# Routed expert rows that carry their own weight: one plain sum over four rows in place of four weighted terms

## The chip, the cores and the metric

The kernel runs on one core of a Trainium2 chip. The metric is the device time of one execution in microseconds (us); before the change it is 1063.45 us, the median of 3 runs (1062.4 to 1063.65).

## The reference, cut to what matters

The input is 16 batches of 128 rows of width 256. A gated cross-attention comes first, then a block with causal self-attention (16 heads), and then, on the 2048 rows `x2`, a mixture of 16 experts of which each row uses 4, beside one shared expert:

```
probs = softmax(x2 @ gate_w.T);  top_w, top_i = top_k(probs, 4);  top_w /= sum(top_w)
act = silu(g) * u                            # g, u from x2 @ w1[e], 176 wide
down = act @ w2[e]                           # 256 wide
routed = sum over the 4 chosen experts of wfull[t, e] * down[t, e]
out = x + tanh(g_ffn) * (hid + routed + shared)
```

The gate `tanh(g_ffn)` is folded into the routing weights; `zfin` in the kernel holds everything of the result but the routed part.

## The kernel before, in words

Weights are kept in SBUF as two float16 halves (`whi`, `wlo`), so each product is three matmuls (lines 649 to 651). Groups of 4 batches go through cross-attention and self-attention; the order of the steps on each engine there is written out by hand in `ORDER`.

After the last group the mixture of experts runs in these stages:

1. **Routing.** For each group `r_soft` (VectorE) makes the probabilities, the top four, and for every row a destination in `y4` for each expert; these 16 words stand in the row behind its 256 words of data (`xdst` in `xrow`, RW halves to a row). `r_ranks` and `r_place` make the row's four positions in the table `xg`, sorted by expert, and the normalised weights, kept in SBUF as `wts`. `put` (GpSimd, line 1521) scatters the rows to `xg`, 16 indirect DMAs to a group. After the last group's ranks `pads` (line 471) fills up each expert's rows, 9 DMAs issued by SyncE and 7 by ScalarE. Around this stage the shared expert of groups 0 to 2 is computed: `s_gate_up` and `s_down` on TensorE, `s_gate` (tanh, line 1221) and `s_cut` (line 1228) on ScalarE, `s_mid` (lines 1738, 1746) and `s_add` (line 1764) on VectorE, and `s_lo` on GpSimd or VectorE. VectorE also makes the tables of tiles (`counts`, `experts`, `rows`).
2. **The loop over 40 pairs of tiles.** A tile is 128 rows of one expert. SyncE loads both tiles from `xg` (line 627). TensorE turns them (line 1057), multiplies (`gate_up`), turns the product (lines 1087, 1088) and multiplies again (`down_tile`). VectorE copies the turned tile (`take`, 2095), picks the destination of the tile's expert out of the 16 words (`select`, 2102 and 2106), writes it as an index (`index`, 2114), makes the product (`expert`, 2120 and 2122) and the low half (`lo_tile`, 2127). ScalarE does `tanh` (1389), `cut_tile` (1395) and `store` (1401), which copies the down product from PSUM. GpSimd sends the rows to `y4` (`send`, 1576).
3. **The combination.** When all rows lie in `y4`, SyncE loads them back, 16 DMAs of 512 KB (line 634), four rows of 256 to each token. ScalarE multiplies rows 0 and 3 by their weights in place (`ends`, 1235), GpSimd adds these two (`add_ends`, 1506), VectorE adds row 1 by its weight to `zfin` and row 2 by its weight to that (`mix`, 2147 and 2151), and GpSimd adds the two sums (`add_mid`, 1512). SyncE writes each batch out (line 638). The shared expert of group 3 runs at the same time (`SHL` is 3) and its steps stand between those of the first batches in the queues of ScalarE, GpSimd and VectorE; `s_add(SHL)` is needed for the last four batches.

A semaphore for a load (`yb_sem`) covers two batches at first, then four, and two again at the end.

Of the kernel before, what the change touches and what calls it, by code (L numbers as in the profile page):

```python
# [12 lines left out]
P = 128  # L13
NB, S, D = 16, 128, 256
KC = D // P
# [38 lines left out]
RW = 2 * D + 2 * NE  # L54
# [73 lines left out]
def build(nc, x, yT, wa, wall, cst, ident, identb, maskb, pad, xg, y4, zb, x1d, x2t, out):  # L128
    assert (WRES - NH * HW) % SMALL == 0 and sum(CUTS) == NH
    with ExitStack() as ctx:  # L130
        def sb(name, shape, dt):
            return ctx.enter_context(nc.sbuf_tensor(name, shape, dt))
# [47 lines left out]
        wts = sb("wts", [P, NB * TOPK], F32)  # L180
# [43 lines left out]
        xdst = xrow[:, :].rearrange("p (j c) -> p j c", j=GB)[:, :, D:D + NE]  # L224

# [110 lines left out]
        def wcol(w, off, n=P):  # L336
# [24 lines left out]
        xin = [halves(ATT + 544 * b, 544).rearrange("p (i c) -> p i c", i=2) for b in range(4)]  # L361
        xinw = [words(ATT + 544 * b, 544).rearrange("p (i c) -> p i c", i=2) for b in range(4)]
        xt = [halves(ATT + 2176 + 512 * b, 512).rearrange("p (l k t) -> p l k t", l=2, k=KC) for b in range(2)]
        m_t = [words(ATT + 3200 + 512 * b, 2 * EI).rearrange("p (i n) -> p i n", i=2) for b in range(2)]
# [4 lines left out]
        selw = [words(ATT + 4224 + 48 * b, 48) for b in range(2)]  # L369
        yb = ([whi[:, EX_TOP - 2048 * (n + 1):EX_TOP - 2048 * n].bitcast(F32) for n in range(8)] +  # L370
              [wlo[:, EX_TOP - 2048 * (n + 1):EX_TOP - 2048 * n].bitcast(F32) for n in range(8)])
        ob = [words(ATT + 256 * n, 256) for n in range(NB)]
# [73 lines left out]
        def yb_sem(b):  # L446

            return (0, 0, 1, 1, 2, 2, 2, 2, 3, 3, 3, 3, 4, 4, 5, 5)[b]

        def yb_full(b):  # L450

            return 64 if 4 <= b < 12 else 32
# [25 lines left out]
        def _(sp):  # L478
# [154 lines left out]
            for b in range(NB):  # L633
                sp.dma_start(yb[b], y4[b * S * TOPK:(b + 1) * S * TOPK, :].rearrange(  # L634
                    "(p k) d -> p (k d)", k=TOPK)).then_inc(sem(f"yb{yb_sem(b)}"), 16)
            for b in range(NB):
                sp.wait_ge(sem("mixed"), b + 1)
                sp.dma_start(out[b], ob[b]).then_inc(sem("out_done"), 16)
            sp.wait_ge(*seen("out_done", 16 * (NG - 1 + NB)))
# [490 lines left out]
        def _(act):  # L1130
# [99 lines left out]
            def ends(b):  # L1230

                act.wait_ge(sem(f"yb{yb_sem(b)}"), yb_full(b))
                for k in (0, TOPK - 1):
                    c = slice(k * D, (k + 1) * D)
                    last = A(yb[b][:, c], yb[b][:, c], ACT.Copy, scale=wts[:, b * TOPK + k:b * TOPK + k + 1])
                last.then_inc(sem("y_ends"), 1)

# [159 lines left out]
            def store(u, v):  # L1397

                act.wait_ge(sem("d_ps"), u + (CH + 4))
                act.wait_ge(sem("y_free"), u + 1)  # L1400
                A(ybuf[v].rearrange("p i d -> p (i d)"), bank(DB[v % 2]), ACT.Copy).then_inc(sem("d_bank"), 1)  # L1401
# [12 lines left out]
            ends(0)  # L1414
            s_cut(SHL, 1)
            ends(1)
            s_cut(SHL, 2)
            for b in range(2, NB):
                ends(b)
# [3 lines left out]
        def _(pool):  # L1423
# [79 lines left out]
            def add_ends(b):  # L1503

                pool.wait_ge(sem("y_ends"), b + 1)
                TT(yb[b][:, 0:D], yb[b][:, 0:D], yb[b][:, 3 * D:4 * D], ALU.add).then_inc(sem("y_sum"), 1)  # L1506

            def add_mid(b):

                pool.wait_ge(sem("y_mid"), b + 1)  # L1510
                pool.wait_ge(sem("y_sum"), b + 1)
                TT(ob[b], ob[b], yb[b][:, 0:D], ALU.add).then_inc(sem("mixed"), 1)
# [81 lines left out]
            add_ends(0)  # L1594
            s_lo(SHL, 1)
            add_ends(1)
            s_lo(SHL, 2)
            for b in range(2, NB):
                add_ends(b)
                add_mid(b - 2)  # L1600
            add_mid(NB - 2)
            add_mid(NB - 1)


        @block.vector
        def _(dve):
# [311 lines left out]
            def r_soft(g):  # L1918

                dve.wait_ge(sem("rt_exp"), g + 1)  # L1920
                link(g, 2, V.tensor_reduce(rt_s, rt_e, AX.X, ALU.add))
                link(g, 3, V.reciprocal(rt_r, rt_s))
                link(g, 4, TT(rt_p, rt_e, rt_r.unsqueeze(2).broadcast_to(b16), ALU.mult))
                for j in range(GB):
                    last = V.max(rt_8[:, j, :], rt_p[:, j, :])
                link(g, 5, last)
                for j in range(GB):
                    last = V.max_index(rt_ix[:, j, :], rt_8[:, j, :], rt_p[:, j, :])
                link(g, 6, last)
                link(g, 7, V.tensor_copy(rt_xf, rt_ix[:, :, 0:TOPK]))  # L1930
                link(g, 8, TT(rt_eq, cs[:, C_IOTA:C_IOTA + NE].unsqueeze(1).unsqueeze(3).broadcast_to(b64),
                              rt_xf.unsqueeze(2).broadcast_to(b64), ALU.is_equal))
                V.tensor_reduce(rt_m, rt_eq, AX.X, ALU.max).then_inc(sem("rt_m"), 1)
                link(g, 9, TT(rt_t, rt_eq, kio.unsqueeze(1).unsqueeze(1).broadcast_to(b64), ALU.mult))
                link(g, 10, V.tensor_reduce(rt_k, rt_t, AX.X, ALU.add))
                if g >= 1:
                    dve.wait_ge(sem("put_done"), g)
                TT(xdst, rt_k, dst.unsqueeze(2).broadcast_to(b16), ALU.add).then_inc(sem("rt_dst"), 1)

            def r_ranks(g):  # L1940

                dve.wait_ge(sem("rk_ps"), g + 1)
                link(g, 11, TT(rt_b, bank(TB)[:, 128:192].rearrange("p (j e) -> p j e", j=GB),
                               run.unsqueeze(1).broadcast_to(b16), ALU.add))
                TT(run, run, bank(TB)[:, 192:192 + NE], ALU.add).then_inc(sem("rt_run"), 1)

            def r_place(g):

                link(g, 12, TT(rt_t, rt_eq, rt_b.unsqueeze(3).broadcast_to(b64), ALU.mult))
                link(g, 13, V.tensor_reduce(rt_pf, rt_t.rearrange("p j e k -> p j k e"), AX.X, ALU.add))  # L1950
                V.tensor_copy(pos, rt_pf.rearrange("p j k -> p (j k)")).then_inc(sem("rt_pos"), 1)
                link(g, 14, V.tensor_scalar(dst, dst, float(T * TOPK), None, ALU.add))
# [144 lines left out]
            def select(u, v, n):  # L2097

                b = v % 2
                dve.wait_ge(sem(f"xin{v}"), n)  # L2100
                for i in range(2):
                    last = STT(selw[b][:, 16 * i:16 * i + 16], cs[:, C_IOTA:C_IOTA + NE],
                               etab[:, bass.ds(u * 2 + i, 1)], xinw[v][:, i, D:D + NE], ALU.is_equal, ALU.mult)
                last.then_inc(sem("sel_free"), 1)
                dve.wait_ge(sem("sel_free"), u + 5)
                V.tensor_reduce(selw[b][:, 32:34], selw[b][:, 0:32].rearrange("p (i e) -> p i e", i=2),
                                AX.X, ALU.add).then_inc(sem("dve_step"), 1)

            def index(u, v):

                dve.wait_ge(sem("dve_step"), u + (NG * RC + TC + 1))
# [31 lines left out]
            def mix(b):  # L2143

                for n in (b, b + 1):
                    dve.wait_ge(sem(f"yb{yb_sem(n)}"), yb_full(n))
                    STT(ob[n], yb[n][:, D:2 * D], wts[:, n * TOPK + 1:n * TOPK + 2],
                        zfin[n // GB][:, n % GB * D:(n % GB + 1) * D], ALU.mult, ALU.add).then_inc(sem("dve_step"), 1)
                for n in (b, b + 1):
                    dve.wait_ge(sem("dve_step"), NG * RC + TC + PAIRS + n + 1)  # L2150
                    STT(ob[n], yb[n][:, 2 * D:3 * D], wts[:, n * TOPK + 2:n * TOPK + 3], ob[n], ALU.mult,
                        ALU.add).then_inc(sem("y_mid"), 1)
# [109 lines left out]
```

## Time and profile before

| what | us |
|---|---|
| median of 3 runs | 1063.45 |
| the profiled execution's own time | 1062.56 |
| its span | 1060.6 |
| TensorE busy | 912.0 (86%) |
| VectorE busy | 788.8 (74%) |
| ScalarE busy | 633.8 (60%) |
| GpSimd busy | 545.1 (51%) |

The difference between the span and the execution's own time, 1.96 us, lies outside the records. The shares are averages over stages that differ: in the stretch 1010 to 1061 us TensorE is busy for 15.15 us and GpSimd for 34.00 us of 51.

### The profile page before, as it was taken

What the parts mean: (1) busy time and instruction counts of PE and PEld (TensorE: products, weight loads), DVE (VectorE), ACT (ScalarE), POOL (GpSimd) and SP (SyncE); (2) the same over time, 40 slices, a digit from 0 to 9 for tenths busy, and PEclk for the clock granted to TensorE, in tenths of its full rate; (3) what the DMA queues carried; (4) which work ended last, traced back from release to release, by engine and by line L of the source; (5) the groups of instructions that cost most, each with busy time, mean ns of one, the idle gap of its engine ahead of it and who ended that gap; (6) DMA issues with size and microseconds to landing.
All of it is one profiled execution on the core that took longest, in us unless ns stands there. A gap on an engine that the chain in (4) does not pass through costs nothing. (4 is left out here: it accounts for less than half of the span.)

```text
span 1060.6 us, 24259 instructions
## 1 busy us (share of the span) xinstructions
PE 912.0 (86%) x8457; PEld 639.3 (60%) x8457; DVE 788.8 (74%) x1847; ACT 633.8 (60%) x1561; POOL 545.1 (51%) x626
## 2 busy tenths in 40 slices
PE   1377779999999999999999999999982699999960
PEld 0134446776777676776676677767751377777730
DVE  4489887778788988888988776787663676777646
ACT  2377767787877777778776765757530033333342
POOL 1787874456466364877562443204435034444467
PEclk9986769999999999999999999999997699999985
DMA  4222240101001011211000113031314344444264
GB/s 140 67 89 81 70 136 21 28 16 41 22 17 28 21 48 36 67 45 58 16 21 29 57 65 132 21 112 57 122 51 147 85 120 130 135 132 137 82 269 157
DMA packets 45589, 82.43 MB, mean 78 GB/s; under 512 B 6624, under 2 KB 34400, under 8 KB 45024
## 3 DMA queue, kind: packets, MB, share of 16 engines
q1 hardware_dynamic: 38336, 60.50, 18.4%
q0 software_dynamic: 6912, 19.41, 5.0%
q8 instruction: 72, 1.18, 0.5%
q10 hardware_dynamic: 224, 0.98, 0.3%
q14 instruction: 45, 0.37, 0.1%
HBM read 54.11 MB, written 31.20 MB: 80 GB/s over the span
## 5 line engine op out<-in xcount | busy, mean ns | idle before, releaser
L649 PE MATMUL ps<-whi,ar 128*128 128x256 f16 (+1 forms) x880 | 249.3, 283 | 36.5 <-issue 18.6
L651 PE MATMUL ps<-whi,ar 128*128 128x256 f16 (+1 forms) x880 | 248.8, 283 | 0.0
L650 PE MATMUL ps<-wlo,ar 128*128 128x256 f16 (+1 forms) x880 | 248.7, 283 | 0.0
L1528 POOL TENSOR_TENSOR ar<-ar,sm 128x512 f32<-128x512 f32 x64 | 69.9, 1092 | 162.6 <-DVE sm L1818 162.6
L1576 POOL DMA_INDIRECT y<-ar,idx x80 | 76.9, 962 | 119.0 <-ACT ar L1401 81.7
L1432 POOL TENSOR_TENSOR sm<-sm,mhalf 128x1 f32<-128x1 f32 (+1 forms) x72 | 124.0, 1722 | 6.1
L649 PEld LDWEIGHTS ps<-whi,ar 128*128 128x128 f16 x880 | 86.6, 98 | 66.4 <-issue 31.2
L649 PE MATMUL ps<-ar 128*128 128x128 f16 (+1 forms) x768 | 117.2, 206 | 7.9 <-DVE ar L1702 5.7
L650 PE MATMUL ps<-ar 128*128 128x128 f16 (+1 forms) x768 | 116.8, 206 | 0.0
L651 PE MATMUL ps<-ar 128*128 128x128 f16 (+1 forms) x768 | 116.8, 206 | 0.0
L649 PE MATMUL ps<-ar,whi 128*128 128x512 f16 x292 | 111.7, 382 | 0.1
L650 PE MATMUL ps<-ar,whi 128*128 128x512 f16 x292 | 111.2, 381 | 0.0
L651 PE MATMUL ps<-ar,wlo 128*128 128x512 f16 x292 | 111.1, 381 | 0.0
L1481 POOL TENSOR_TENSOR ar<-ar 128x512 f16<-128x512 f32 x64 | 76.1, 1190 | 55.6 <-ACT ar L1192 55.5
L1256 ACT ACTIVATE ar<-ps 128x512 f16<-128x512 f32 x128 | 76.6, 600 | 38.4 <-PE ps L651 33.8
L1787 DVE SCALAR_TENSOR_TENSOR ar<-ps,ar 128x512 f16<-128x512 f32 x128 | 86.5, 680 | 16.8 <-ACT ar L1256 15.3
L651 PEld LDWEIGHTS ps<-whi,ar 128*128 128x128 f16 x880 | 86.9, 99 | 17.2
L650 PEld LDWEIGHTS ps<-wlo,ar 128*128 128x128 f16 x880 | 86.8, 99 | 17.0
L1280 ACT ACTIVATE ar<-ps,sm 128x128 f32<-128x128 f32 x256 | 90.7, 379 | 0.0
L649 PEld LDWEIGHTS ps<-ar 128*128 128x128 f16 x768 | 72.1, 98 | 18.5 <-issue 11.9
L650 PEld LDWEIGHTS ps<-ar 128*128 128x128 f16 x768 | 71.1, 98 | 12.7 <-issue 0.8
L1395 ACT ACTIVATE ar<-ps 128x512 f16<-128x512 f32 x40 | 23.9, 597 | 87.3 <-PE ps L1088 81.3
(236 smaller groups left out, 2339.0 us busy)
## 6 DMA issues: line engine op xcount, KB each, us to landing
ar<-xg SPq DMA_DIRECT2D x80, 136.0 KB
ar<-in_wall SPq DMA_DIRECT2D x16, 512.0 KB
stg<-in_wall SPq DMA_DIRECT2D x32, 188.0 KB
ar<-in_wall SPq DMA_DIRECT2D x8, 608.0 KB
whi<-y SPq DMA_DIRECT2D x8, 512.0 KB, 6.6
wlo<-y SPq DMA_DIRECT2D x8, 512.0 KB, 13.6
xg<-in_pad SPq DMA_DIRECT2D x1, 2176.0 KB
xg<-x1d SPq DMA_DIRECT2D x4, 512.0 KB, 3.8
```

The source lines that it names most:

```text
L649: mm(o, l_hi, r_hi, start=start, stop=False, skip_group_check=True)
L650: mm(o, l_hi, r_lo, start=False, stop=False, skip_group_check=True)
L651: return mm(o, l_lo, r_hi, start=False, stop=stop, skip_group_check=True)
L1256: A(qkT[:, w, 0, :], bank(QKV[b]), ACT.Copy, scale=QK_SCALE).then_inc(sem(("q_hi", "k_hi")[w]), 1)
L1280: last = A(pr[:, j, :], bank(SB_)[:, j * S:(j + 1) * S], ACT.Exp, bias=nm4[:, j:j + 1], accum_out=es4[:, j:j + 1])
L1395: A(m_hl[b][:, 0].rearrange("p c t -> p (c t)"), bank(MB), ACT.Copy).then_inc(sem("me_hi"), 1)
L1432: TT(out, tmp, mhalf[:, 0:w], ALU.pow).then_inc(sem(name + "_rs"), 1)
L1481: TT(to[:, 1].rearrange("p h q -> p (h q)"), of, to[:, 0].rearrange("p h q -> p (h q)"), ALU.subtract).then_inc(sem("xa_pl"), 1)
L1528: TT(pr, pr, eq4.unsqueeze(2).broadcast_to([P, GB, S]), ALU.mult).then_inc(sem("p_n"), 1)
L1576: nc.gpsimd.indirect_dma_start(out=y4, out_offset=bass.IndirectOffsetOnAxis(ap=idx[:, 2 * v + i:2 * v + i + 1], axis=0), in_=ybuf[v][:, i, ...
L1787: STT(qkT[:, w, 1, :], bank(QKV[b]), QK_SCALE, qkT[:, w, 0, :], ALU.mult, ALU.subtract).then_inc(sem(("q_lo", "k_lo")[w]), 1)
```

## The change: what it does

- Each routed row now carries 32 words behind its data, 16 destinations and 16 weights (RW goes from 544 to 576 halves, 1088 to 1152 bytes). `r_soft` writes the weight of every expert (`xwgt`), for which the sum of the top four, its reciprocal and the product move into it from `r_place`.
- `select` picks destination and weight in one go, 32 products and 4 sums to a pair where there were 16 to a product and 2 sums; `index` copies both.
- `store` waits for the index as well and copies the two tiles one by one, each times its row's weight.
- In the combination `ends`, `add_ends` and `add_mid` are gone. Two batches are loaded by one DMA of 1 MB. `mix` is one TENSOR_REDUCE over the four rows, for two batches; GpSimd adds `zfin` (`add_z`), and one DMA writes two batches out.
- VectorE's steps of the shared expert's last chunk now come ahead of the first `mix`.

```diff
-RW = 2 * D + 2 * NE
+RW = 2 * D + 4 * NE
@@ r_soft
+                link(g, 11, V.tensor_reduce(rt_s2, rt_8[:, :, 0:TOPK], AX.X, ALU.add))
+                link(g, 12, V.reciprocal(rt_r2, rt_s2))
                 if g >= 1:
                     dve.wait_ge(sem("put_done"), g)
+                STT(xwgt, rt_p, gt[:, 2:3], rt_r2.unsqueeze(2).broadcast_to(b16), ALU.mult, ALU.mult)
                 TT(xdst, rt_k, dst.unsqueeze(2).broadcast_to(b16), ALU.add).then_inc(sem("rt_dst"), 1)
@@ r_place
-                link(g, 15, V.tensor_reduce(rt_s2, rt_8[:, :, 0:TOPK], AX.X, ALU.add))
-                link(g, 16, V.reciprocal(rt_r2, rt_s2))
-                w_g = wts[:, g * GB * TOPK:(g + 1) * GB * TOPK]
-                STT(w_g.rearrange("p (j k) -> p j k", j=GB), rt_8[:, :, 0:TOPK], gt[:, 2:3],
-                    rt_r2.unsqueeze(2).broadcast_to([P, GB, TOPK]), ALU.mult, ALU.mult)
@@ store
                 act.wait_ge(sem("y_free"), u + 1)
-                A(ybuf[v].rearrange("p i d -> p (i d)"), bank(DB[v % 2]), ACT.Copy).then_inc(sem("d_bank"), 1)
+                act.wait_ge(sem("idx"), u + 1)
+                for i in range(2):
+                    last = A(ybuf[v][:, i, :], bank(DB[v % 2])[:, i * D:(i + 1) * D], ACT.Copy,
+                             scale=wt4[:, 2 * v + i:2 * v + i + 1])
+                last.then_inc(sem("d_bank"), 1)
@@ select
-                    last = STT(selw[b][:, 16 * i:16 * i + 16], cs[:, C_IOTA:C_IOTA + NE],
-                               etab[:, bass.ds(u * 2 + i, 1)], xinw[v][:, i, D:D + NE], ALU.is_equal, ALU.mult)
+                    last = STT(selw[b][:, 32 * i:32 * i + 32].rearrange("p (w e) -> p w e", w=2),
+                               cs[:, C_IOTA:C_IOTA + NE].unsqueeze(1).broadcast_to([P, 2, NE]), etab[:, 2 * u + i:2 * u + i + 1],
+                               xinw[v][:, i, D:D + 2 * NE].rearrange("p (w e) -> p w e", w=2), ALU.is_equal, ALU.mult)
@@ index
-                V.tensor_copy(idx[:, 2 * v:2 * v + 2], selw[v % 2][:, 32:34]).then_inc(
-                    sem("idx"), 1)
+                V.tensor_copy(wt4[:, 2 * v:2 * v + 2], got[:, :, 1])
+                V.tensor_copy(idx[:, 2 * v:2 * v + 2], got[:, :, 0]).then_inc(sem("idx"), 1)
@@ SyncE
+            for m in range(NB // 2):
+                sp.dma_start(yb[m].rearrange("p (a c) -> p a c", a=2), y4[2 * m * S * TOPK:(2 * m + 2) * S * TOPK, :].rearrange(
+                    "(a p k) d -> p a (k d)", a=2, k=TOPK)).then_inc(sem(f"yb{yb_sem(m)}"), 16)
@@ GpSimd
+            def add_z(m):
+
+                pool.wait_ge(sem("y_sum"), m + 1)
+                pool.wait_ge(sem("fin"), m // 2 + 1)
+                TT(ob[m], ob[m], zfin[m // 2][:, m % 2 * 512:m % 2 * 512 + 512], ALU.add).then_inc(sem("mixed"), 1)
@@ VectorE
+            def mix(m):
+
+                dve.wait_ge(sem(f"yb{yb_sem(m)}"), yb_full(m))
+                V.tensor_reduce(ob[m].rearrange("p (a d) -> p a d", a=2),
+                                yb[m].rearrange("p (a k d) -> p a d k", a=2, k=TOPK), AX.X, ALU.add).then_inc(sem("y_sum"), 1)
             s_mid(SHL, 0)
             s_mid(SHL, 1)
+            s_mid(SHL, 2)
             mix(0)
-            s_mid(SHL, 2)
-            mix(2)
-            mix(4)
+            mix(1)
             s_add(SHL)
-            for b in range(6, NB, 2):
-                mix(b)
+            for m in range(2, NB // 2):
+                mix(m)
```

## Rows read from the trace of the kernel before

**Rows 1.** The chain of waits, 1005 to 1061 us: start, us, what.
```profile
1024.77 16.43 DMA wlo<-y
1042.15 0.89 POOL wlo L1506
...
1053.03 0.68 POOL ar L1512
```

**Rows 2.** Timeline of VectorE, 985 to 1061 us: start, us, line, operation, count [idle before].
```profile
1024.10 0.68 DVE L1738 SCALAR_TENSOR_TENSOR ar<-ar,ps 128x512 f32<-128x512 f32 x1
1024.88 0.69 DVE L1746 SCALAR_TENSOR_TENSOR ar<-ar,ps 128x512 f32<-128x512 f32 x1
...
1030.94 0.88 DVE L2147 SCALAR_TENSOR_TENSOR ar<-whi,wts 128x256 f32<-128x256 f32 x2 [2.22 <-DMA whi<-y]
...
1033.01 1.27 DVE L1764 SCALAR_TENSOR_TENSOR ar<-ps,gt,ar 128x1024 f32<-128x1024 f32 x1
...
1049.29 1.80 DVE L2151 SCALAR_TENSOR_TENSOR ar<-wlo,wts,ar 128x256 f32<-128x256 f32 x2
```

**Rows 3.** Timeline of ScalarE, the same stretch.
```profile
1021.00 0.60 ACT L1221 ACTIVATE ar<-ps 128x512 f32<-128x512 f32 x1 [4.11 <-PE ps L651]
1022.04 0.91 ACT L1235 ACTIVATE whi<-whi,wts 128x256 f32<-128x256 f32 x2 [0.44 <-DMA whi<-y]
...
1035.90 4.90 ACT L1235 ACTIVATE wlo<-wlo,wts 128x256 f32<-128x256 f32 x12 [1.66 <-DMA wlo<-y]
1041.23 1.71 ACT L1235 ACTIVATE wlo<-wlo,wts 128x256 f32<-128x256 f32 x4 [0.43 <-DMA wlo<-y]
```

**Rows 4.** VectorE's groups by line and shape: busy us, mean ns | idle.
```profile
L1696 DVE TENSOR_REDUCE ps<-ps 128x64 f32<-128x128 f32 x64 | 18.9, 295 | 1.5
...
L1950 DVE TENSOR_REDUCE rn<-ar 128x16 f32<-128x256 f32 x4 | 2.5, 616 | 0.1
...
L1935 DVE TENSOR_REDUCE ar<-ar 128x64 f32<-128x256 f32 x4 | 1.7, 420 | 0.1
...
L2033 DVE TENSOR_REDUCE tab<-ar 128x80 f32<-128x1280 f32 x1 | 1.5, 1486 | 0.0
```

**Rows 5.** GpSimd's groups by line and shape, and the issues of the tail (KB, us to landing).
```profile
L1528 POOL TENSOR_TENSOR ar<-ar,sm 128x512 f32<-128x512 f32 x64 | 69.9, 1092 | 162.6 <-DVE sm L1818 162.6
...
out<-ar SPq DMA_DIRECT2D x16, 128.0 KB, 1.7
```

**Rows 6.** VectorE, the routing of the last group.
```profile
796.69 0.23 DVE L1938 TENSOR_TENSOR xrow<-ar,rn 128x64 f32<-128x64 f32 x1
796.84 0.22 DVE L1943 TENSOR_TENSOR ar<-ps,rn 128x64 f32<-128x64 f32 x1
...
798.77 0.17 DVE L1953 TENSOR_REDUCE ar<-ar 128x4 f32<-128x16 f32 x1
798.97 0.18 DVE L1954 RECIPROCAL ar<-ar 128x4 f32<-128x4 f32 x1
799.18 0.23 DVE L1956 SCALAR_TENSOR_TENSOR wts<-ar,gt 128x16 f32<-128x16 f32 x1
```

**Rows 7.** The same stretch on GpSimd and ScalarE.
```profile
799.51 1.07 POOL L1521 DMA_INDIRECT xg<-xrow,rn  x1 [4.62 <-DVE rn L1951]
...
818.63 0.96 POOL L1521 DMA_INDIRECT xg<-xrow,rn  x1 [0.30 <-issue]
...
820.02 0.63 ACT L1228 ACTIVATE ar<-ar 128x512 f16<-128x512 f32 x1 [21.71 <-issue]
```

**Rows 8.** Two pairs of the loop, VectorE, then ScalarE.
```profile
902.45 0.36 DVE L2114 CAST idx<-ar 128x2 uint32<-128x2 f32 x1
902.51 0.68 DVE L2095 COPY ar<-ps 128x1024 f16<-128x1024 f16 x1
903.12 0.38 DVE L2102 SCALAR_TENSOR_TENSOR ar<-cs,tab,ar 128x16 f32<-128x16 f32 x2
...
904.02 0.69 DVE L2127 TENSOR_TENSOR ar<-ps,ar 128x512 f16<-128x512 f32 x1 [0.31 <-ACT ar L1395]
...
903.89 0.59 ACT L1401 ACTIVATE ar<-ps 128x512 f32<-128x512 f32 x1
905.18 0.46 ACT L1389 ACTIVATE ar<-ps 128x352 f32<-128x352 f32 x1 [0.70 <-PE ps L651]
```

More of the change, by code:

```diff
@@ L179, in build @@
         rn = sb("rn", [P, 64], F32)
-        wts = sb("wts", [P, NB * TOPK], F32)
+        wt4 = sb("wt4", [P, 8], F32)
         tab = sb("tab", [P, 4 * NT + 4 * NE], F32)
@@ L224, in build @@
         xdst = xrow[:, :].rearrange("p (j c) -> p j c", j=GB)[:, :, D:D + NE]
+        xwgt = xrow[:, :].rearrange("p (j c) -> p j c", j=GB)[:, :, D + NE:D + 2 * NE]
         xn = words(CR, 256)
@@ L360, in build @@
         up16 = words(ATT + NT * NE, NE * NE).rearrange("p (f e) -> p f e", e=NE)
[L361 to L364, printed above, removed]
+        xin = [halves(ATT + RW * b, RW).rearrange("p (i c) -> p i c", i=2) for b in range(4)]
+        xinw = [words(ATT + RW * b, RW).rearrange("p (i c) -> p i c", i=2) for b in range(4)]
+        xt = [halves(ATT + 4 * RW + 512 * b, 512).rearrange("p (l k t) -> p l k t", l=2, k=KC) for b in range(2)]
+        m_t = [words(ATT + 3328 + 448 * b, 2 * EI).rearrange("p (i n) -> p i n", i=2) for b in range(2)]
         m_p = [words(512 * b, 2 * EI).rearrange("p (i n) -> p i n", i=2) for b in range(2)]
@@ L368, in build @@
         ybuf = [words(CR + 512 * n, 512).rearrange("p (i d) -> p i d", i=2) for n in range(4)]
[L369 to L372, printed above, removed]
+        selw = [words(ATT + 4224 + 72 * b, 72) for b in range(2)]
+        yb = [(whi, wlo)[m // 4][:, LATE0 + 4096 * (m % 4):LATE0 + 4096 * (m % 4 + 1)].bitcast(F32) for m in range(NB // 2)]
+        ob = [words(ATT + 512 * m, 512) for m in range(NB // 2)]
         GUB, TXB, MB, DB = (0, 2), 4, 5, (6, 7)
@@ L444, in unit_at, with yb_sem, yb_full @@
             return slot - slot // 3 if slot % 3 != 2 and slot < SMALL * 3 // 2 else None
[L446 to L452, printed above, removed]
+        def yb_sem(m):
+            return (0, 1, 2, 2, 3, 3, 4, 5)[m]
+        def yb_full(m):
+            return 32 if 2 <= m < 6 else 16
         def chunk(g, c):
@@ L632, in _ @@
                 sp.wait_ge(sem(f"y_put{b}"), 32 * (PAIRS // 2))
[L633 to L639, printed above, removed]
+            out_d = out.rearrange("b s d -> s b d")
+            for m in range(NB // 2):
+                sp.dma_start(yb[m].rearrange("p (a c) -> p a c", a=2), y4[2 * m * S * TOPK:(2 * m + 2) * S * TOPK, :].rearrange(
+                    "(a p k) d -> p a (k d)", a=2, k=TOPK)).then_inc(sem(f"yb{yb_sem(m)}"), 16)
+            for m in range(NB // 2):
+                sp.wait_ge(sem("mixed"), m + 1)
+                sp.dma_start(out_d[:, 2 * m:2 * m + 2, :], ob[m].rearrange("p (a d) -> p a d", a=2)).then_inc(
+                    sem("out_done"), 16)
+            sp.wait_ge(*seen("out_done", 16 * (NG - 1 + NB // 2)))
         @block.tensor
@@ L1228, in s_cut @@
                 A(me_hl[n % 2][:, 0, :], me_p[n % 2], ACT.Copy).then_inc(sem("me_hi"), 1)
[L1230 to L1236, printed above, removed]
             def cut_unit(u):
@@ L1413, in _ @@
             s_gate(SHL, 2)
-            ends(0)
             s_cut(SHL, 1)
-            ends(1)
             s_cut(SHL, 2)
-            for b in range(2, NB):
-                ends(b)
         @block.gpsimd
@@ L1501, in s_lo @@
                     sem("me_lo"), 1)
[L1503 to L1512, printed above, removed]
+            def add_z(m):
+                pool.wait_ge(sem("y_sum"), m + 1)
+                pool.wait_ge(sem("fin"), m // 2 + 1)
+                TT(ob[m], ob[m], zfin[m // 2][:, m % 2 * 512:m % 2 * 512 + 512], ALU.add).then_inc(sem("mixed"), 1)
             def put(g, n):
@@ L1593, in _ @@
             s_lo(SHL, 0)
-            add_ends(0)
             s_lo(SHL, 1)
-            add_ends(1)
             s_lo(SHL, 2)
[L1598 to L1602, printed above, removed]
+            for m in range(NB // 2):
+                add_z(m)
         @block.vector
@@ L1942, in r_ranks @@
                 dve.wait_ge(sem("rk_ps"), g + 1)
-                link(g, 11, TT(rt_b, bank(TB)[:, 128:192].rearrange("p (j e) -> p j e", j=GB),
+                link(g, 13, TT(rt_b, bank(TB)[:, 128:192].rearrange("p (j e) -> p j e", j=GB),
                                run.unsqueeze(1).broadcast_to(b16), ALU.add))
@@ L1947, in r_place @@
             def r_place(g):
-                link(g, 12, TT(rt_t, rt_eq, rt_b.unsqueeze(3).broadcast_to(b64), ALU.mult))
-                link(g, 13, V.tensor_reduce(rt_pf, rt_t.rearrange("p j e k -> p j k e"), AX.X, ALU.add))
+                link(g, 14, TT(rt_t, rt_eq, rt_b.unsqueeze(3).broadcast_to(b64), ALU.mult))
+                link(g, 15, V.tensor_reduce(rt_pf, rt_t.rearrange("p j e k -> p j k e"), AX.X, ALU.add))
                 V.tensor_copy(pos, rt_pf.rearrange("p j k -> p (j k)")).then_inc(sem("rt_pos"), 1)
-                link(g, 14, V.tensor_scalar(dst, dst, float(T * TOPK), None, ALU.add))
-                link(g, 15, V.tensor_reduce(rt_s2, rt_8[:, :, 0:TOPK], AX.X, ALU.add))
-                link(g, 16, V.reciprocal(rt_r2, rt_s2))
-                w_g = wts[:, g * GB * TOPK:(g + 1) * GB * TOPK]
-                STT(w_g.rearrange("p (j k) -> p j k", j=GB), rt_8[:, :, 0:TOPK], gt[:, 2:3],
-                    rt_r2.unsqueeze(2).broadcast_to([P, GB, TOPK]), ALU.mult, ALU.mult)
+                link(g, 16, V.tensor_scalar(dst, dst, float(T * TOPK), None, ALU.add))
             steps = {"1:stats": x1_stats, "1:mean": x_mean, "1:x_norm": x1_norm, "1:v_row": x1_query,
@@ L2233 @@
     pad = np.zeros((1 + SPARE, P, RW // 2), np.float32)
-    pad[0, :, D:] = TOK * TOPK + np.arange(NE) * P + np.arange(P)[:, None]
-    pad[1:, :, D:] = TOK * TOPK + NE * P + np.arange(SPARE * P).reshape(SPARE, P, 1)
+    pad[0, :, D:D + NE] = TOK * TOPK + np.arange(NE) * P + np.arange(P)[:, None]
+    pad[1:, :, D:D + NE] = TOK * TOPK + NE * P + np.arange(SPARE * P).reshape(SPARE, P, 1)
     pad = pad.reshape(-1, RW // 2)
```

12 lines of the change are left out of this document (2 added, 10 removed).

## The prediction

> **What bounds the kernel now.** I read the page's busy shares first, then the chain of waits, then the timelines of the stages that the edits touch. TensorE is the busy engine up to the end of the pair loop, so most edits there need cover to be free; the combination behind it is a stage of its own. In its chain [rows 1] the loads back from `y4` stand from 1024.77 to 1041.2, and from 1042 on GpSimd's adds follow one another to 1053.71. The reader is to see two things. The last loads land at 1041.2 (ScalarE's wait ends there) [rows 3], so nothing can finish the last batches before that. And the 12.5 us behind it are GpSimd's queue, two adds of 0.9 us to a batch, with VectorE's products (done by 1051.1 [rows 2]) just ahead. From GpSimd's end to the end of the span are 6.9 us, of which the last output DMA is 1.7 [rows 5]; that rest I keep.
>
> Who ends last is therefore read from 1022 to 1054 alone: today GpSimd with 32 adds there, tomorrow whoever has the longest queue.
>
> **The combination, after.** ScalarE has nothing left but the shared expert. GpSimd has 8 adds of 128x512; the row of this shape is 1.09 us [rows 5], together 8.7 us. VectorE has 8 reductions of 2048 elements each in place of 32 products. Everything hangs on what such a reduction costs. No row has it, so I bound it.
>
> *Lower bound.* The contiguous reductions give a straight line: 256 elements 420 ns, 1280 elements 1486 ns [rows 4], that is 1.041 ns an element and 153 ns fixed. For 2048: 0.153 + 2.132 = 2.29 us.
>
> *Upper bound.* `mix` doesn't read contiguously: its inner index is the four rows, 256 words apart, so that each element read lies 1 KB from the last. The only reduction of before that reads SBUF with a wide inner step is line 1950 in `r_place` (`"p j e k -> p j k e"`, step 4 words, 16 bytes): 616 ns for the 256 elements that line 1935 reads in 420 [rows 4]. With the same 153 ns fixed that is 1.81 ns an element, 0.77 more. For 2048: 0.153 + 3.70 = 3.86 us. If the true cost is two cycles, twice 1.041 ns, and the small case hid part of its fixed cost, it is 0.153 + 4.26 = 4.42 us. Against it stands line 1696, which reads PSUM with an inner step of 17 words, 128 elements in 295 ns, where the line gives 286 [rows 4]: no surcharge there. I take 3.86, since `yb` lies in SBUF like line 1950's tile, and 2.29 and 4.42 are the ends.
>
> The Trainium skill (Advanced Engine Details and Errata, Memory Cachelines) says that SBUF is read by lines of 16 bytes and that an access pattern pays when each access goes to another line. Line 1950 steps exactly one line each time and agrees with it (616 against 420 ns). By that rule a step of 1 KB pays as well, and the sum below is what it gives; the same section expects PSUM to be worse, which the 295 ns of line 1696 don't show.
>
> *The queue.* In order: `s_mid(3,2)`, mix 0, mix 1, `s_add(3)`, mix 2 to 7. ScalarE's tanh for that chunk runs at 1021.00 to 1021.60 [rows 3], after a matmul that the change doesn't move. Today VectorE takes it up at 1024.10, behind mix(0) [rows 2]; after, at about 1021.65. Two products, 0.78 apart and 0.69 long, end at 1023.1. The first two batches are there by 1022.04 [rows 3], so mix 0 starts near 1023.0. Consecutive instructions of VectorE start some 0.075 us before the one ahead is recorded as ended (1.80 for two of 0.94 [rows 2]), so a reduction takes 3.79 of the queue. Eight are 30.3, `s_add` 1.20 (1.27 long) [rows 2]: 1023.0 + 30.3 + 1.2 + 0.1 = 1054.6. The waits for loads, 1030.94 for mix 2 and 3, 1035.90 for mix 4 and 5, 1041.23 for mix 7 [rows 2, 3], have all ended when their turn comes (mix 2 at 1031.8, mix 4 at 1039.4, mix 7 at 1050.7). `s_add` doesn't wait either: the last chunk's cut and low half come about 2.4 us earlier on ScalarE and GpSimd, which no longer have `ends` and `add_ends` ahead. Then the handover to GpSimd, about 0.3, and the last add, 1.09: 1056.0. GpSimd ends today at 1053.71. The stage gives **+2.3 us**. The last output DMA is twice as large, 256 KB; at the pace of the loads (14 batches of 512 KB between the landings at 1022.04 and 1041.23 [rows 3], 382 GB/s) 128 KB more are **+0.3**.
>
> With VectorE's reduction at 4.42 the same sum is 8 x 0.56 = 4.5 more.
>
> **Routing, last group.** `r_soft` gets three instructions ahead of `xdst` and so ahead of ranks, pads and puts. From where the same three stand now [rows 6]: 0.20 and 0.21 from start to start, and 0.15 for a product of 64 (the spacing of lines 1938 and 1943). That is 0.56. What follows them hangs together: the first put waits for the position (799.51), the 16 puts run to 819.6 back to back, and ScalarE, held in its pad DMAs for 21.7 us, comes back at 820.02, right behind them; its cut then leads through VectorE's tables to the first tile load [rows 7]. So **+0.55** goes through. That the three vanish from `r_place` gives nothing, VectorE idles there. The rows are 5.9% longer; if the hold of ScalarE were bound by bytes it would be 1.3 more, if by the pace of the puts, 1.27 apart whatever their size, nothing. I take nothing, and keep 0 to 1.8 for the whole step. In groups 0 to 2 the three only change places inside attention: 0.
>
> **The pair loop.** VectorE: the `select` products have 16 elements more each, the sum 32 more, at 1.04 ns: 0.07 us; the extra copy, by the spacing of line 2114 to 2095, 0.06 to 0.2. Together about 0.2 a pair. It stands ahead of `lo_tile`, where VectorE waits 0.31 in one pair and 0.9 in the other [rows 8]. ScalarE: two copies of 256 in place of one of 512 (0.59 us); a weighted copy of 256 is spaced 0.41 in rows 3 (0.91 for two), so 0.86 to 0.59: up to +0.3. It stands ahead of the next tanh, which waits 0.70 for TensorE in one pair and not at all in the other; there the low half comes about 0.2 late, 0.5 before TensorE needs it. The new wait for `idx` is met two pairs early. SyncE's loads are four pairs ahead. I take **0**. Without that cover, 0.3 a pair or up to 12 us over 40. The last `send` starts up to 0.3 later and with it the loads back; in the forecast mix 0 starts a microsecond after landing and hides it.
>
> **Sum.** 2.3 + 0.3 + 0.55 = +3.15 us on the profiled 1062.56, hence 1065.7. The median of the runs is 0.9 above that execution: 1063.45 + 3.15 = **1066.6 us**.
>
> **The rivals.**
> *A, faster: the strided reduction costs no more than a contiguous one.* For it speaks the PSUM row, against it line 1950. Then each takes 2.21 of the queue; mix 0 and 1 end at 1027.5, `s_add` by 1030.1, mix 2 and 3 wait for 1031.1, mix 4 for 1036.1, and mix 4 to 7 run on to 1045.0; GpSimd ends at 1046.4, 7.3 before today. With the 0.3 and 0.55: 1063.45 - 6.4 = 1057.0. It decides below 3.2 us a reduction: the sum is nought at 3.86 - 3.15/8 = 3.47, and 2.1 us faster at 3.2. The Trainium skill (VectorE: DVE Perf Modes, The perf-mode tier table) lists TENSOR_REDUCE at its basic speed for every type and memory; taken as one element a cycle, it gives this case.
> *B: the surcharge is between the two,* 3.2 to 3.7 us, by the same working 1061.4 to 1065.3, no change.
> *C: the pair loop has less cover than I read,* 0.2 a pair on top of the forecast: +8, 1074.6. Against it the waits in rows 8.
> *D: two cycles an element or worse,* part of the forecast's own side: 1071.
>
> **How the numbers follow.** The forecast with D has 0.60 (1065 to 1072), A 0.24 (1055 to 1059), B 0.12, C 0.04. About 0.2% (2.1 us) is what can be told from no change. Slower: 0.60; same: 0.14, B and the edges; faster: 0.26. The forecast's own range is 1064.5 to 1071.5; the range over the cases is 1056.0 to 1072.0.
>
> **What would show it.** The reduction's mean in VectorE's rows: 3.8 to 4.4 against 2.3. VectorE without idle time from 1023 to 1055 and the chain on its `mix` line, not on GpSimd or the loads. The first put 0.55 later than 799.5. The loop as long as before. A reduction near 2.3 us, or a loop longer by some microseconds, would make the prediction wrong.

## The result, and the profile after

The changed kernel takes 1066.15 us (median of 24 runs, 1062.27 to 1073.09), the one before 1061.26 beside it (24 runs, 1057.42 to 1063.65): ratio 1.005, 95% interval 1.0036 to 1.0065, so 5.3 us slower (3.8 to 6.9). The forecast was slower by 3.15 us, 1066.6. The kernel before is two microseconds faster in these runs than in the three of the prediction; the difference is what counts.

The two profiled executions alone would not show it. Their spans are 1060.6 and 1060.4 us, their own times 1062.56 and 1062.21. The second of these lies below all 24 runs of the changed kernel, 3.9 us under their median. So the stages have to be laid side by side, and a stage of this one trace can be shorter than usual. The combination first: VectorE's timeline of the changed kernel, which answers to [rows 2] (start, us, line, operation).

```profile
1021.85 0.69 DVE L1730 SCALAR_TENSOR_TENSOR ar<-ar,ps 128x512 f32<-128x512 f32 x1
1022.45 7.26 DVE L2130 TENSOR_REDUCE ar<-whi 128x512 f32<-128x2048 f32 x2
1029.61 1.30 DVE L1748 SCALAR_TENSOR_TENSOR ar<-ps,gt,ar 128x1024 f32<-128x1024 f32 x1
1030.80 7.19 DVE L2130 TENSOR_REDUCE ar<-whi 128x512 f32<-128x2048 f32 x2
1037.89 14.31 DVE L2130 TENSOR_REDUCE ar<-wlo 128x512 f32<-128x2048 f32 x4
```

VectorE has no gap from the first reduction to the last. GpSimd follows one by one (its timeline, the first row and the last; in brackets how long it was idle, and whose result ended that):

```profile
1026.24 1.27 POOL L1501 TENSOR_TENSOR ar<-ar,whi 128x512 f32<-128x512 f32 x1 [1.80 <-DVE ar L2130]
...
1052.27 1.26 POOL L1501 TENSOR_TENSOR ar<-ar 128x512 f32<-128x512 f32 x1 [2.28 <-DVE ar L2130]
```

The bound has moved from GpSimd's queue to VectorE's, and ends at the same place: GpSimd's last add ends at 1053.53 against 1053.71 in [rows 1]. The first load back is issued at 1016.76 against 1017.08, so the stage is 36.8 us long against 36.6. What one reduction costs stands in VectorE's groups by shape (busy us, mean ns), beside the one that answers to [rows 4]:

```profile
L2130 DVE TENSOR_REDUCE ar<-whi 128x512 f32<-128x2048 f32 x4 | 14.4, 3660 | 0.0
L2130 DVE TENSOR_REDUCE ar<-wlo 128x512 f32<-128x2048 f32 x4 | 14.3, 3654 | 0.0
...
L1937 DVE TENSOR_REDUCE rn<-ar 128x16 f32<-128x256 f32 x4 | 2.5, 613 | 0.1
```

3.66 us, that is 1.71 ns an element behind the fixed 0.153 us that the prediction read from [rows 4]; the forecast had 3.86.

The pair loop is where the prediction saw nothing and something is. From the first tanh to the last it takes 161.1 us, before 157.8. The pairs alternate. Before they take 4.0 and 4.24 us, after 4.0 and 4.46, from tanh to tanh. ScalarE after, two pairs (answers to [rows 8]):

```profile
897.31 0.60 ACT L1389 ACTIVATE ar<-ps 128x512 f16<-128x512 f32 x1 [2.78 <-PE ps L1090]
897.80 0.83 ACT L1397 ACTIVATE ar<-ps,wt 128x256 f32<-128x256 f32 x2
898.52 0.47 ACT L1383 ACTIVATE ar<-ps 128x352 f32<-128x352 f32 x1
900.73 0.60 ACT L1389 ACTIVATE ar<-ps 128x512 f16<-128x512 f32 x1 [1.74 <-issue]
901.22 0.83 ACT L1397 ACTIVATE ar<-ps,wt 128x256 f32<-128x256 f32 x2
902.52 0.46 ACT L1383 ACTIVATE ar<-ps 128x352 f32<-128x352 f32 x1 [0.46 <-PE ps L653]
```

The store is 0.83 us for its two copies (0.59 before), and in one pair of two the tanh starts without a gap behind it. What ends TensorE's idle time says what it does there. In the waits of the loop (845 to 1010 us; total us, times, longest), first before, then after:

```profile
PE ps L649 <- DVE ar L2127: 2.2, 5, 1.5
```
```profile
PE ps L651 <- DVE ar L2111: 6.9, 18, 1.6
```

Both rows are the down matmuls waiting for the low half of `lo_tile`. One such wait after the change:

```profile
897.94 0.69 DVE L2111 TENSOR_TENSOR ar<-ps,ar 128x512 f16<-128x512 f32 x1 [0.66 <-ACT ar L1389]
898.77 0.28 PE L651 MATMUL ps<-whi,ar 128*128 x1 [0.31 <-DVE ar L2111]
```

It was already so before the change, in one pair of two (PEld is TensorE's loading of weights):

```profile
900.61 0.69 DVE L2127 TENSOR_TENSOR ar<-ps,ar 128x512 f16<-128x512 f32 x1 [0.93 <-ACT ar L1395]
901.43 0.10 PEld L649 LDWEIGHTS ps<-whi,ar 128*128 128x128 f16 x1 [0.29 <-issue]
901.44 0.28 PE L649 MATMUL ps<-whi,ar 128*128 x1
```

The low half ends at 901.30 and the down matmuls start 0.14 behind it, with some 0.3 us without a weight load. These gaps are too short for the list of waits, which is why the row of before counts only 5. The prediction took its cover from the other pair.

The 1.7 us output DMAs of [rows 5] are 256 KB each now and take 3.4 us in the median, yet from GpSimd's last add to the end of the span are 6.9 us in both kernels. The last output DMA isn't what these 6.9 us wait for: it lands at 1055.42 before and at 1055.70 after, 4.7 us or more ahead of the end. The last record of length is a drain on GpSimd, at the end of its program, which ends at 1060.34 and 1060.17. That is 6.63 us behind GpSimd's last add in both, and in every other trace of this case too. Where VectorE does the last add instead (runs 8, 9, 10 and 12), that drain is over early, and only 2.7 us remain behind the last add, with the output DMA in them. So whether the last add stands on GpSimd or on VectorE is worth 4.1 us. The prediction was right to keep the 6.9 us whole, but not to let a longer output DMA add to them.

### The profile page after: what moved, and what is told of

Its sections match the earlier page's. It is cut to its first block and busy times, and to the rows that moved or that the text cites. A ratio compares the mean times of both kernels' runs of the same rounds, so it can differ in the third digit from the quotient of the medians.

```text
span 1060.4 us, 24238 instructions
## 1 busy us (share of the span) xinstructions
PE 908.3 (86%) x8457; PEld 637.8 (60%) x8457; DVE 797.3 (75%) x1863; ACT 630.3 (59%) x1569; POOL 529.4 (50%) x602
## 5 line engine op out<-in xcount | busy, mean ns | idle before, releaser
L1250 ACT ACTIVATE ar<-ps 128x512 f16<-128x512 f32 x128 | 76.6, 600 | 37.9 <-PE ps L653 34.8
L1510 POOL DMA_INDIRECT xg<-xrow,rn x64 | 65.9, 1030 | 21.1 <-issue 15.9
```

What stands on the lines that cost most here:

```text
L1250: A(qkT[:, w, 0, :], bank(QKV[b]), ACT.Copy, scale=QK_SCALE).then_inc(sem(("q_hi", "k_hi")[w]), 1)
L1510: nc.gpsimd.indirect_dma_start(out=xg, out_offset=bass.IndirectOffsetOnAxis(ap=pos[:, n:n + 1], axis=0), in_=xrow[:, (n // TOPK) * (RW // ...
```

## The experiments

All ratios are to the kernel before, run beside them on the same chip. Three of them leave the routing weights out of the result and one sums other elements, as their expectations say. "The loop" is from the first tanh to the last, in the one profiled execution of each kernel.

**1. The store as before.**
```diff
-                for i in range(2):
-                    last = A(ybuf[v][:, i, :], bank(...)[:, i * D:(i + 1) * D], ACT.Copy, scale=wt4[...])
-                last.then_inc(sem("d_bank"), 1)
+                A(ybuf[v].rearrange("p i d -> p (i d)"), bank(DB[v % 2]), ACT.Copy).then_inc(sem("d_bank"), 1)
```


> The changed kernel, but `store` copies both tiles in one go and unweighted, as before (the weights are left out of the result); the longer `select` and the second copy in `index` stay. In the changed kernel's trace the pair loop, from the first tanh to the last store, takes 169.3 us against 165.9 before: every second pair 4.47 instead of 4.24 us. Theory S (ScalarE's two copies, 0.83 against 0.59 us, push the next tanh and with it VectorE): this run's loop is back at about 166.0 and the time 3.3 us under the changed kernel's, +2 over before. Theory V (VectorE's 0.2 us more ahead of the low half): the loop stays at 169 and the time at +5. Both in part: 167 to 168.


Measured: 1062.58 us, 1.0011 (0.9997 to 1.0025). The loop takes 157.8 us, and the slow pairs 4.24.

**2. `select` and `index` as before.** The edit puts back `select`'s 16 words to a product and `index`'s one copy, and scales the store by the gate.


> The changed kernel, but `select` and `index` handle destinations alone, as before; `store` still makes two scaled copies, with the gate in place of the weight (so the routing weights are left out of the result). Theory S: loop stays at 169, time at +5 over before. Theory V: loop back at 166, time about +2. If both edits push the same wait one after the other: about half, 167.5.


Measured: 1065.51 us, 1.004 (1.0019 to 1.006). The loop takes 161.3 us, the slow pairs 4.46. So it is the store, all of it that can be measured: VectorE's additional 0.14 us to a pair (from `index` to the end of `select`, 1.40 us against 1.26) have their cover, ScalarE's 0.24 don't. By the ratios the store costs 4.1 us, by the loop's length 3.3. The loop's step is clear of the scatter of single traces: the six with this order of `store`, `index` and tanh and two copies have 161.1 to 162.2 us, the four with one copy 156.7 to 157.8. What part of the 0.24 us is the second instruction and what part the scale wasn't separated.

**3. The reduction over neighbours.**
```diff
-                                yb[m].rearrange("p (a k d) -> p a d k", a=2, k=TOPK), AX.X, ALU.add)
+                                yb[m].rearrange("p (a d k) -> p a d k", a=2, k=TOPK), AX.X, ALU.add)
```


> The changed kernel, but the reduction reads four neighbouring words instead of four rows 256 words apart (it sums other elements; same count, same output). If the wide step is what a reduction of 3.66 us pays for: 2.29 us each, VectorE then waits for the loads (last landing about 1041), GpSimd ends some 7 us earlier than 1053.5, and the time is 6 to 7 us under the changed kernel's, that is about 1 to 2 us under before. If the four-dimensional pattern or the number of outputs is the price: 3.66 us again and no change in time.


Measured: 1057.84 us, 0.9964 (0.9945 to 0.9983), 9 us under the changed kernel. Its groups by shape:

```profile
L2130 DVE TENSOR_REDUCE ar<-whi 128x512 f32<-128x2048 f32 x4 | 9.0, 2279 | 2.6 <-DMA whi<-y 2.6
L2130 DVE TENSOR_REDUCE ar<-wlo 128x512 f32<-128x2048 f32 x4 | 8.9, 2279 | 0.6 <-DMA wlo<-y 0.6
```

Same count, same number of outputs and of dimensions; only the steps differ, 1 word instead of 256 in the inner index and 4 instead of 1 in the one outside it. So the wide step costs 1.38 us on 2048 elements, 0.67 ns each, and VectorE waits for loads once it is gone. From the first load back to GpSimd's end are 29.3 us, 7.5 less; the rest of the 9 us lies inside the intervals, which leave some 2.5 us either way.

**4. Adds in place of the reduction.**
```diff
-                V.tensor_reduce(ob[m]..., yb[m].rearrange("p (a k d) -> p a d k", a=2, k=TOPK), AX.X, ALU.add)
+                TT(r[:, :, 0, :], r[:, :, 0, :], r[:, :, 1, :], ALU.add)            # fold: rows 0, 1 += rows 2, 3
+                TT(ob[m]..., r4[:, :, 0, :], r4[:, :, 1, :], ALU.add)               # pair_up
```


> The changed kernel, but the sum over four rows is two TENSOR_TENSOR adds that read contiguously: 1024 elements (1.22 us by the line of 1.041 ns an element and 0.15 fixed), then 512 (0.69), 1.8 us of the queue in place of 3.58. VectorE then waits for the loads, the end comes with the last landing (1041.2) plus fold, add and GpSimd's add of zfin: about 1046 against 1053.5. Time 7 us under the changed kernel's, about 2 under before. Rival: adds with two SBUF inputs are held up by GpSimd's adds, as line 2147 was before (941 ns against 482): then 2 to 3 us less gain.


Measured: 1061.04 us, 1.0000 (0.9986 to 1.0014), 5.3 under the changed kernel, and the rival holds as well: the stage is 32.6 us long, 4.2 less than in the changed kernel. VectorE, then GpSimd, in this run's timelines:

```profile
1041.26 1.22 DVE L2133 TENSOR_TENSOR wlo<-wlo 128x1024 f32<-128x1024 f32 x1
1042.40 1.75 DVE L2139 TENSOR_TENSOR ar<-wlo 128x512 f32<-128x512 f32 x1
...
1041.42 2.18 POOL L1501 TENSOR_TENSOR ar<-ar,whi 128x512 f32<-128x512 f32 x1 [2.73 <-DVE ar L2139]
```

The add of 512 elements takes 0.68 us with GpSimd idle and 1.75 beside its add, and that add 2.18 instead of 1.27. In the changed kernel the reduction, with one input, took 3.63 to 3.71 with GpSimd's adds beside it, and these adds 1.26 to 1.27. The Trainium skill (SBUF — State Buffer, Who interferes with whom) says that a VectorE instruction with two SBUF inputs contends with a GpSimd instruction that reads SBUF, and one with a single input doesn't; both runs agree.

**5. The combination alone.** The kernel before up to and with the loop, the new combination behind it.


> The kernel before in everything up to and with the pair loop (rows of 1088 bytes, destinations alone, one plain store), with the changed kernel's combination behind it; the routing weights are left out of the result. It prices the combination alone. Forecast of the prediction: +2.6 us. By the changed kernel's trace, with 3.66 us a reduction: GpSimd ends 36.8 us after the first load back against 36.6 before, so 0 to +0.5.


Measured: 1059.16 us, 1.0008 (0.9988 to 1.0028): +0.8 us, between -1.3 and +3.0. The stage is 37.0 us long in its trace, 0.4 more than before. Its loop has 156.7 us, 1.1 less than in the trace of before though nothing in it was meant to differ, so by the time alone the combination could cost a microsecond more; the forecast's +2.6 lies inside the interval.

**6. The store behind the tanh.**
```diff
-                if 1 <= u <= PAIRS:
-                    cut_tile(u - 1, (u - 1) % 2)
-                if u >= 2:
-                    store(u - 2, (u - 2) % 4)
+                if u >= 3:
+                    store(u - 3, (u - 3) % 4)
+                if 1 <= u <= PAIRS:
+                    cut_tile(u - 1, (u - 1) % 2)
```


> The changed kernel, complete, but `store` of a pair is issued one step later, right behind the next tanh instead of right ahead of it. Theory S (a longer `store` costs time alone because the next tanh stands behind it): the two copies then cost nothing, every second pair goes from 4.46 back to 4.24 us or below, the loop from first to last tanh from 161.1 to 157.8, the time is 3 to 4 us under the changed kernel's, +1 to +2 over before. Rival: it is the copies' length as such (reading PSUM beside the matmuls, or GpSimd's sends), then nothing changes; or the store now holds up the cut behind it and the loop grows.


Measured: 1072.53 us, 1.012 (1.0087 to 1.0153), 7 us above the changed kernel instead of 3 to 4 below. The loop is 166.0 us, 4.9 more, and from the first load back to GpSimd's end are 39.6 us, 2.8 more, as VectorE's first reduction starts 8.6 us behind that load and not 5.7. The waits of VectorE in the loop (850 to 1010 us) name the reason for the larger part:

```profile
DVE wt L2098 <- POOLq L1572: 18.9, 24, 2.0
...
DVE wt L2098 <- issue: 8.2, 11, 0.8
```

L2098 is `index`. It stands early in VectorE's order and waits there for GpSimd to say that one of four slots is free; with a later store the sends are later, and the wait, 2.8 us in all in the changed kernel, becomes 27.

One thing went as theory S has it. In the changed kernel ScalarE's cut begins late in one pair of two (see "What stays open"); in this run it begins 0.64 us behind the first record of the turn in all 40 pairs. The edit moves nothing but the store, so the place of the store decides on that late cut.

**7. TensorE's register load moved.** `fetch` stands behind `turn_m` instead of ahead of `down_tile`.


> The changed kernel, complete, but TensorE's load of the next expert word (one in two pairs) stands behind the turn of the product instead of ahead of the down matmuls. In one pair of two the cut on ScalarE starts 1.5 to 1.7 us after the first record of the turn, in the other 0.64 us, and that late cut is what the down matmul of the pair after waits for. Theory F (the load in the sequencer delays what stands behind it in that pair): the late cut disappears, both pairs take 4.0 us, loop 157 us or less, and the time is 4 us or more under the changed kernel's. Rival: the wait is another one and the loop stays at 161.


Measured: 1064.43 us, 1.0057 (1.0032 to 1.0082); the loop 161.3 us. Theory F falls.

**8. Late store and adds together.** `zfin` is added by GpSimd for the double batches 0 to 3 and by VectorE for 4 to 7.


> Complete result. The changed kernel with the late store, and the sum over four rows as contiguous adds on VectorE; zfin is added by GpSimd for the first four double batches and by VectorE for the last four, so that no two-input add of VectorE stands beside one of GpSimd. Loop 157.8; in the combination the last landing is 24.2 us after the first load back and behind it VectorE has about four adds of 0.6 to 1.1 us, end 29 to 30 us after that load against 36.6. Time 5 to 7 us under before, 1055 to 1057. If the store theory falls, 4 us more.


Measured: 1058.00 us, 1.0001 (0.9984 to 1.0019). The loop is 165.6 us, as in 6; the combination ends 29.2 us after its first load (VectorE's last add ends at 1055.25, the load is issued at 1026.08), with 2.7 us behind it where the changed kernel has 6.9. Against before, loss and gain cancel.

**9. The adds with the changed kernel's own store.**


> Complete result. The changed kernel with its own store and index, and the combination by contiguous adds, zfin added by GpSimd for the first four double batches and by VectorE for the last four. In the run that had this combination and the late store, VectorE ended 29.2 us after the first load back where GpSimd ended 36.8 after it in the changed kernel. Loop 161 as in the changed kernel. So 7 us under the changed kernel's +5: 1 to 3 us under before.


Measured: 1055.70 us, 0.995 (0.9934 to 0.9965), 5 us under before, where 1 to 3 were expected. The expectation counted the 7.6 us to the last add and left out what stands behind it: the last add is VectorE's here, and the 4.1 us of GpSimd's drain go too.

**10. Late store, late index, adds.**
```diff
-        selw = [words(ATT + 4224 + 72 * b, 72) for b in range(2)]
+        selw = [words(ATT + 4224 + 72 * b, 72) for b in range(4)]
@@ the loop of VectorE
                     expert(u, u % 2)
-                    index(u, u % 4)
...
                     lo_tile(u - 1, (u - 1) % 2)
+                if u < PAIRS:
+                    index(u, u % 4)
```


> Complete result. As the one above, with the store one step later, behind the tanh, and with VectorE's `index` moved behind `lo_tile` (the sums in four buffers instead of two). With the late store alone the loop grew from 161 to 166 us, and VectorE waited 27 us in `index`, 35 times, for GpSimd to set a slot of the four free. Theory: the late store is harmless to the tanh, it was the index's wait for a slot that stopped VectorE; with the index behind the low half that wait has a microsecond or more of cover and the loop is 158 or less, the time 3 us under the one above. Rival: the slot is free later than that and `take` and `select` wait all the same: 162 or more.


Measured: 1048.79 us, 0.9887 (0.9869 to 0.9906), 12 us under before and 7 under run 9, where 3 were expected. The cut is late in 2 pairs of 40. The late index without the late store wasn't run, so how the gain divides between the two is open. The loop is 155.6 us, shorter than that of the kernel before, and `index` waits 1.2 us in all:

```profile
DVE wt L2098 <- POOLq L1572: 1.2, 3, 0.5
```

**11. Longer rows alone.** The kernel before with rows of 1152 bytes.


> The kernel before with rows of 1152 bytes in place of 1088 and nothing else of the change (complete result). From the first put to the first tanh of the pair loop the traces show 46.4 us in both kernels with rows of 1088 bytes, and 42.6 to 46.9, mean 44.6, in the eight with 1152. Theory L (5.9% more bytes cost what they weigh in the pad and put stage): +0.5 to +1.3 us. Rival, from these rows: the longer rows cost nothing or shorten ScalarE's hold in the pad DMAs: 0 to -2 us.


Measured: 1060.53 us, 1.0002 (0.9988 to 1.0016). From the first put to the first tanh it has 46.2 us, like the other two with the old routing. So 64 bytes more to a row cost nothing that can be measured, and they are not what makes that stretch shorter in the changed kernel either.

**12. The weights made in `r_place`.** As 10, with the three instructions moved back.
```diff
@@ r_soft
-                link(g, 11, V.tensor_reduce(rt_s2, rt_8[:, :, 0:TOPK], AX.X, ALU.add))
-                link(g, 12, V.reciprocal(rt_r2, rt_s2))
...
-                STT(xwgt, rt_p, gt[:, 2:3], rt_r2.unsqueeze(2).broadcast_to(b16), ALU.mult, ALU.mult)
@@ r_place, ahead of the positions: the same three
```


> Complete result. As the kernel with late store, late index and adds (0.9887 of before), but the sum of the top four, its reciprocal and the product of the weights stand in `r_place`, ahead of the positions, where the kernel before had their like, instead of in `r_soft`. From the first to the last normalisation of the attention stage (GpSimd) the traces show 596.0, 594.1 and 596.0 us in the three kernels with the old `r_soft` and 596.0 to 599.5, mean 598.0, in the nine with the new one. Theory R (the three instructions in `r_soft` hold up VectorE's next step for attention in each of groups 0 to 2, which the prediction took as nothing): that stage is back at 595.4, and the time is 2 to 3 us under the kernel without this move, about 0.986 of before. Rival: the difference is chance or the longer rows; then 598 and 0.989 again.


Measured: 1042.56 us against 1059.06 for before on that chip, 0.9867 (0.9844 to 0.9889), 14 us by the ratio. The interval meets that of run 10 (0.9869 to 0.9906), so the time alone doesn't prove the step. The length of the attention stage points to it. GpSimd's normalisations in the attention (shortest/median/longest ns, then first and last start), first in run 10, then in this one:

```profile
L1517 POOL TENSOR_TENSOR ar<-ar,sm x64: 1031/1041/1256, 170.1 to 769.0; 128x512 f32<-128x512 f32 x64
```
```profile
L1517 POOL TENSOR_TENSOR ar<-ar,sm x64: 1029/1040/1258, 167.8 to 763.5; 128x512 f32<-128x512 f32 x64
```

598.9 us and 595.7. These two traces alone say little: that of run 10 is of its slowest execution (1052.83 us), this one of its fastest (1041.80), and the loop, the same in both kernels, has 155.6 and 152.8 us in them. But on the two chips where both kinds ran, the old `r_soft` gave 594.1 and 595.9, the new one 597.2 to 598.3 and 598.9 to 599.2. TensorE's busy time in one stretch of that stage, here after and then this run, differs by 0.6 us (us, then busy and count; TensorE stands first):

```profile
300.00:440.00 140.00, 135.74 (x1396) 96.32 (x1394) 121.20 (x301) 107.38 (x283) 76.03 (x89) 1.00 0.10 30
```
```profile
300.00:440.00 140.00, 136.35 (x1407) 96.87 (x1404) 122.06 (x301) 108.00 (x285) 76.71 (x90) 1.00 0.10 30
```

Before it is 136.35 as well, and the next stretch, 440 to 580, has 135.91 before, 135.32 after and 135.80 here. The windows lie at fixed times and not at the same work, so these small differences are weak evidence. Against the theory speaks the profiled execution of the changed kernel itself, whose stage is 596.0 us long like that of before (it is the execution that lies below all 24 runs); the part is likely, at 2 to 3 us, and not settled by a time of its own.

## Why the prediction was right, and where it wasn't

**The direction, the range and the cost of one reduction were right. That the sum came as near as 3.15 us against 5.3 (3.8 to 6.9) is mostly luck.** Nearly all of the 3.15 was the combination, which costs little; most of what the change does cost lies in the loop and in the attention stage, where the prediction put nothing.

- *The reduction pays for the wide step.* Right. 3.86 was taken, 3.66 is measured; the ends were 2.29 and 4.42. Experiment 3 shows it directly: 2.28 us over neighbours. Line 1950, four instructions of 616 ns, gave 0.77 ns an element where `mix` pays 0.67, so the price was 5% too high. The prediction sets the 295 ns of line 1696 against what the Trainium skill says of PSUM (Advanced Engine Details and Errata, Memory Cachelines). That sentence speaks of matmuls, and line 1696 is a reduction on VectorE, so the two don't disagree.
- *The combination costs +2.6.* Over-sized by the traces, which show 0.2 to 0.4; experiment 5 has +0.8 (-1.3 to +3.0), which doesn't exclude it. Eight times 0.20 us of reduction are 1.6 of the difference; VectorE began at 1022.45 where 1023.0 was worked out; and the 0.3 for the larger output DMA didn't come, since the end waits for GpSimd's drain and not for that DMA. GpSimd's add took 1.27 where 1.09 was read from the attention, 0.18 the other way. What the step says of mechanism holds: no wait for a load, VectorE the bound, GpSimd behind it.
- *The pair loop costs nothing.* This is the step that failed. Rival C, less cover in the loop than was read, is what happened, but only in every second pair; it had a chance of 0.04 and a price of +8. Measured are 0.22 in every second pair, 3.3 us in the loop and 4.1 by the ratios, from the store alone (experiments 1 and 2). The prediction listed that the tanh waits "not at all" in one pair, and then granted cover by the 0.5 us that the low half had to spare there. It didn't look at the pair behind, where the down matmuls began 0.14 us after the low half. `index` and `select` do cost nothing, as said, and so does the new wait for the index.
- *The last group's routing, +0.55.* The three instructions take 0.63 from start to start (`xdst` is 1.08 us behind the reduction ahead of it, against 0.45). But the first put, expected 0.55 later than 799.51, is at 799.20 in this trace. And ScalarE doesn't come back "right behind" the puts: in the changed kernel it is back at 814.70, 15.5 us after the first put, with puts issued until 818.5. From the first put to the first tanh are 42.9 us, against 46.4 in before. In ten traces of kernels with the new routing this stretch was 42.6 to 46.9, mean 44.5, with the old one 46.2 to 46.4 in three. So the mean is 1.8 shorter, and together with the 0.63 the +0.55 became a gain of about 1.2, with a scatter larger than itself and a cause that isn't known.
- *Groups 0 to 2 cost nothing.* Likely wrong by 2 to 3 us (experiment 12): the same three instructions in `r_soft` stand ahead of VectorE's steps for the attention, and the ones that they replace in `r_place` stood where they hurt less.
- *Rival A* (a strided reduction as cheap as a contiguous one) is refuted by the 3.66 us, and its price was good: it promised 9.6 us under the forecast, and the contiguous reading gives 9 under the changed kernel.

Added up from the traces and runs, the loop's 3.3, the attention's 2 to 3, the combination's 0.2 to 0.8 and about 1.2 back in the pad stage come to 4 to 6, against 5.3. Of these parts only the loop's is secured clear of the noise by runs of its own.

**What stays open.** In one pair of two ScalarE's cut begins 1.5 us (before) or 1.7 us (after) behind the first record of the turn that it waits for, in the other 0.64. It is this late cut that TensorE ends up waiting for. The edits tie it to the store: with one copy it is 1.5 (1), with two 1.7 (2, 3, 4 and 9), and with the store behind the tanh the late cut is gone in all 40 pairs (6, 8 and 12) or in 38 (10). The records don't show by which wait: the profile puts the cut's wait down to the turn, whose last record ends 0.9 us (before) or 1.1 us (after) ahead of the cut in such a pair, and the ends of matmul records are modelled. TensorE's register load is not it (7): the cut is at 1.6 there, and the loop as long. And why ScalarE is held in its pad DMAs for 9 to 18 us after the first put in the later kernels, where three with the old routing had 20, isn't known. It is not the length of the rows (11), and run 12, with the instructions back in `r_place`, had the shortest hold, 9.2 us.

## What to carry to other kernels

An engine that is busy at the top of a loop isn't proof that the others have slack: before adding a quarter of a microsecond to an instruction, look at every phase of the loop for the place where two engines meet within 0.2 us, and at what stands right behind the instruction in its own queue. A plain sum over strided rows is no cheaper than the products that it replaces; contiguous adds are, if the neighbour engine isn't made to read SBUF at the same time. An early wait for a free slot in a busy engine's order ties it to the slowest consumer: moved three steps down, with two more small buffers, that wait turned an edit that cost 7 us into one that gained as much. And look at what stands behind the last instruction: here the engine that did the last add decided on 4.1 us, more than the whole forecast.

## What the runs showed of the hardware

- A TENSOR_REDUCE on VectorE that reads SBUF with an inner step of 1 KB takes 1.71 ns an element behind a fixed 0.15 us, with neighbouring words 1.04 (3.66 and 2.28 us for 2048); a step of 16 bytes took about as much, 0.61 us for 256.
- Two ScalarE copies of 128x256 out of PSUM, each with a scale for each row, take 0.83 us where one of 128x512 takes 0.59.
- A VectorE add of 128x512 with both inputs in SBUF takes 0.68 us alone and 1.75 beside a GpSimd add, and makes that add 2.18 instead of 1.27 us.
- At the program's end GpSimd's drain ends 6.63 us behind its last add, in all 14 traces. With that add as the last work of the kernel 6.9 us remain to the end of the span, with VectorE's as the last 2.7.
